# Clips and high parts of two attention units as one operation each, and the pair's normalisation moved between the low parts

**Profiler page.** How to read it: one execution, slowest core, us unless ns; L and a number is a source line. 1 busy time by engine, 2 the same in 40 slices (tenths; PEclk the granted TensorE clock), 3 DMA queues, 4 the chain that set the end, 5 groups by cost and what they waited for, 6 DMA issues and landing times. The chain is left out here.

```text
span 1137.0 us, 33918 instructions
## 1 busy us (share of the span) xinstructions
PE 984.4 (87%) x13359; PEld 715.8 (63%) x13360; DVE 922.9 (81%) x1675; ACT 768.4 (68%) x1156; POOL 173.9 (15%) x166
## 2 busy tenths in 40 slices
PE   2788899998999989889999999986965989999893
PEld 1456566666666656656666666765964767677672
DVE  4799998999999999999899999985942666666662
ACT  3789888888988879788898898773631443434341
POOL 3010000012000001200000100001782222222221
PEclk9999999999999999999999999995556999999997
DMA  6300000300000030000030000025661232222223
GB/s 210 109 2 2 2 2 2 105 2 21 2 2 2 3 105 20 2 2 2 3 118 7 21 2 2 2 83 198 205 205 58 38 47 38 44 40 38 46 38 93
DMA packets 39776, 54.66 MB, mean 48 GB/s; under 512 B 2872, under 2 KB 35632, under 8 KB 39504
## 3 DMA queue, kind: packets, MB, share of 16 engines
q1 hardware_dynamic: 31840, 42.18, 11.8%
q0 software_dynamic: 7232, 9.60, 5.2%
q10 hardware_dynamic: 592, 1.24, 0.3%
HBM read 35.90 MB, written 19.21 MB: 48 GB/s over the span
## 5 line engine op out<-in xcount | busy, mean ns | idle before, releaser
L544 DVE SCALAR_TENSOR_TENSOR space<-space 128x1024 f16<-128x1024 f16 x256 | 316.0, 1237 | 16.1 <-ACT space L403 13.2
L403 ACT ACTIVATE space<-space 128x1024 f16<-128x1024 f32 x256 | 267.6, 1055 | 48.5 <-DVE space L539 48.0
L396 ACT ACTIVATE space<-ps 128x1024 f32<-128x1024 f32 x256 | 248.2, 1023 | 48.1 <-PE ps L772 47.8
L789 PE MATMUL ps<-vals,space 128*128 128x65 f16 x2048 | 203.3, 196 | 0.9 <-DVE space L544 0.7
L791 PE MATMUL ps<-vals_lo,space 128*128 128x64 f16 x2048 | 203.4, 194 | 0.0
L793 PE MATMUL ps<-vals_s,space 128*128 128x65 f16 x2048 | 203.0, 195 | 0.0
L789 PEld LDWEIGHTS ps<-vals,space 128*128 128x128 f16 x2048 | 189.3, 99 | 6.1 <-DVE space L544 1.3
L791 PEld LDWEIGHTS ps<-vals_lo,space 128*128 128x128 f16 x2048 | 188.7, 99 | 5.1
L1122 ACT ACTIVATE w_odd<-ps,b_now 128x128 f32<-128x128 f32 x312 | 89.2, 368 | 150.6 <-PE ps L1348 150.6
L793 PEld LDWEIGHTS ps<-vals_s,space 128*128 128x128 f16 x2048 | 188.8, 98 | 0.0
L539 DVE TENSOR_SCALAR space<-space 128x1024 f32<-128x1024 f32 x256 | 167.7, 687 | 22.3 <-ACT space L396 22.1
(11 more groups left out here) (203 smaller groups left out, 1844.2 us busy)
## 6 DMA issues: line engine op xcount, KB each, us to landing
w_even<-in_L_ffn_fc_w SPq DMA_DIRECT2D x12, 512.0 KB, 4.7
w_odd<-in_L_ffn_fc_w SPq DMA_DIRECT2D x12, 512.0 KB, 5.8
rows_by_expert<-blank SPq DMA_DIRECT2D x4, 1325.0 KB, 11.9
xf<-rows_by_expert SPq DMA_DIRECT2D x39, 132.5 KB, 2.1
w_even<-in_ctx SPq DMA_DIRECT2D x4, 1024.0 KB, 6.6
space<-in_L_ffn_fc_w SPq DMA_DIRECT2D x8, 512.0 KB, 7.3
w_even<-in_x SPq DMA_DIRECT2D x4, 512.0 KB, 7.4
space<-in_L_xattn_Wkv SPq DMA_DIRECT2D x2, 1024.0 KB, 13.2
```

Of the source, the lines that this page charges most:

```text
L396: act.activation(expo[:, u % E_RING], ps[:, bank:bank + 2, :].rearrange("p a b -> p (a b)"), ACT.Exp, scale=DH ** -0.5, bias=math.log(LO_S ...
L403: act.activation(p_hi[:, u % P_RING], expo[:, u % E_RING], ACT.Copy, scale=1 / LO_SCALE).then_inc(hi_done, 1)
L544: dve.scalar_tensor_tensor(out=p_lo[:, u % P_RING], in0=p_hi[:, u % P_RING], scalar=-LO_SCALE, in1=expo[:, u % E_RING], op0=ALU.mult, op1= ...
L789: pe.matmul(o_ps(h, n, OW), p_hi[:, slot, w], vals[:, parity, st, h, 0:OW], start=st == 0 and n == 0, stop=False, skip_group_check=True)
```

**Old kernel.**

| what | value |
|---|---|
| median of 3 runs | 1133.7 us |
| profiled execution, its own time | 1138.76 us |
| its span | 1137.0 us |
| mean granted TensorE clock | 0.938 |
| TensorE busy | 984.4 us (87%) |
| VectorE busy | 922.9 us (81%) |
| ScalarE busy | 768.4 us (68%) |
| GpSimd busy | 173.9 us (15%) |

**Task.**

```python
lat = layernorm(latents); ctx = layernorm(context)
q = heads(lat @ Wq); k, v = heads(split(ctx @ Wkv))
attn = einsum('bhnd,bhsd->bhns', q, k) * scale
attn = clip(attn, -11.0, 11.0)
attn = softmax(attn, axis=-1)
out = einsum('bhns,bhsd->bhnd', attn, v)
return out @ Wo + bo
```

**Change tried.** The two clips of a step become one VectorE operation of 2048 columns, which waits for both exponentials. The two high parts become one ScalarE operation of 2048 columns, which waits for that clip. Both side pieces of a step come ahead of the high part on ScalarE and ahead of the first low part on VectorE (before, one stood between the two). The pair's normalisation moves from the head of the next pair's first step to the pair's own last step, between the two low parts.

```diff
-            def hi(u):
-                act.wait_ge(clip_done, u + 1)
+            def hi_two(u):
+                act.wait_ge(clip_done, u + 2)
                 if u >= P_RING:
-                    act.wait_ge(pv_done, u - P_RING + 1)
-                act.activation(p_hi[:, u % P_RING], expo[:, u % E_RING], ACT.Copy,
-                               scale=1 / LO_SCALE).then_inc(hi_done, 1)
+                    act.wait_ge(pv_done, u - P_RING + 2)
+                e, p = u % E_RING, u % P_RING
+                act.activation(p_hi[:, p:p + 2].rearrange("p r n -> p (r n)"), expo[:, e:e + 2].rearrange("p r n -> p (r n)"),
+                               ACT.Copy, scale=1 / LO_SCALE).then_inc(hi_done, 2)
...
                         side(b, m, j)
-                        if u + LEAD < UNITS_ALL:
-                            hi(u + LEAD)
                         side(b, m, j + 1)
                         if u + LEAD < UNITS_ALL:
-                            hi(u + LEAD + 1)
+                            hi_two(u + LEAD)
...
-            def clip(u):
-                dve.wait_ge(exp_done, u + 1)
-                e = expo[:, u % E_RING]
+            def clip_two(u):
+                dve.wait_ge(exp_done, u + 2)
+                e = expo[:, u % E_RING:u % E_RING + 2]
                 dve.tensor_scalar(e, e, LO_SCALE * math.exp(CLIP), LO_SCALE * math.exp(-CLIP),
-                                  ALU.min, ALU.max).then_inc(clip_done, 1)
+                                  ALU.min, ALU.max).then_inc(clip_done, 2)
...
-                        if j == 0 and pair > 0:
-                            out_norm(pair - 1)
                         if u + LEAD < UNITS_ALL:
-                            clip(u + LEAD)
-                            clip(u + LEAD + 1)
+                            clip_two(u + LEAD)
                         side(b, m, j)
+                        side(b, m, j + 1)
                         if u + LEAD < UNITS_ALL:
                             lo(u + LEAD)
-                        side(b, m, j + 1)
+                        if j == UNITS - 2:
+                            out_norm(pair)
                         if u + LEAD < UNITS_ALL:
                             lo(u + LEAD + 1)
...
-            out_norm(PAIRS - 1)
             attn_lo(PAIRS - 1)
```

More of the change, by code:

```diff
@@ L442, in _ @@
             proj_hi_part(0, 3)
-            hi(0)
             proj_hi_part(0, 4)
-            hi(1)
+            hi_two(0)
             act.wait_ge(blank_done, 1)
@@ L663, in _ @@
             proj_lo_part(0, 2)
-            clip(0)
-            clip(1)
+            clip_two(0)
             proj_lo_part(0, 3)
+            proj_lo_part(0, 4)
             lo(0)
-            proj_lo_part(0, 4)
             lo(1)
```

**Effect.** New time over old: 1.0484, so slower.

The changed kernel takes 1190.94 us (median; 1185.88 to 1192.88) against 1135.03 us before: ratio 1.0484, 95% interval 1.0445 to 1.0523. It is slower by 56 us. The profiled executions have spans of 1188.4 and 1137.0 us, 51 us apart; the execution profiled before was a little slower than the median (1138.76 us).

What follows compares the result with a forecast made beforehand. The prediction took VectorE's fixed order of clip, high part and low part in the attention as the bound. Its terms, 106 - 9 - 38 = +59 us, gave 1192 us, with a range of 1155 to 1214 us.

Steps and rivals of the forecast that it cites:

- The limit: In the attention, the whole +59 us falls on the path, as each step's clip, high and low part follow VectorE's fixed order.
- The uncovered wait: In the attention, VectorE idles while side pieces fail to cover the joint high part: 3.3 us a pair, 106 us over 32.
- The two hand-overs: Between VectorE and ScalarE around the joint high part: some 0.1 us more on top of its 1.95 us.
- The saving on the clip: On VectorE in the attention, one joint clip instead of two saves about 0.07 us a step, 9 us over 128 steps.
- What is given back: Of VectorE's earlier idle time, about 46 us over the attention stage, some 38 us were expected to be absorbed.
- The step that failed: Reason for the 38 us absorbed in the attention: TensorE no longer waits for a late normalisation and exponentials come early.
- The other side: In the attention, earlier normalisation frees TensorE's late turn, side pieces cover most of the high part: about 1105 us; faster 0.12.

**Why the prediction was right, and the one step that was not.**

**The main cause.** The kernel is 56 us slower because of the joint high part. With the new order kept but clips and high parts as operations of 1024 columns, the kernel took 1103.6 us; with the high parts joined as well, 1199.1 us; with the clips joined on top, the changed kernel, 1190.9 us. So the new order by itself gained 32 us against the kernel before (1135.7 us beside it), and the joining took 87 us. In the same three kernels VectorE's idle time ahead of the low parts was 2.9, 109.5 and 110.2 us. The operation itself is no slower than two (1911 ns against 2.00 us for a pair), but no low part starts before all of it is done.

**The limit.** The prediction put the whole loss on the path, because clip, high part and low part of each step follow one another in VectorE's fixed order; and it said that VectorE hardly waited before only because ScalarE made the first high part while VectorE still clipped the second unit and did a side piece. That held. VectorE's waits ahead of clips and low parts came to 8 us in the kernel of 1103.6 us, 24 at 1114.4, 38 before (1135.7), 51 at 1136.0, 110 at 1190.9 and at 1199.1, and 197 at 1291.2. The time less these waits is between 1081 and 1097 us in all seven kernels.

**The uncovered wait.** The prediction had 3.3 us a pair, 106 us in all, left over once the side pieces are taken off the joint high part. It measured 110.2 us, 3.4 us a pair. The four steps of a pair were forecast at 0.9, 1.0, 1.1 and 0.3 us; summed over the trace and divided by the 32 pairs they are 0.87, 1.00, 1.14 and 0.44 us. Single pairs differ: one showed 0.83, 1.43, 1.43 and 0.43 us, and a middle step with one more piece of work showed 0.82 us. The two hand-overs, put at 0.1 us, took 0.08 and 0.03 us.

**The saving on the clip.** Forecast at 0.07 us a step, 9 us; two clips took 1.28 us, the joint one 1.216 us. Joining the clips beside the joint high part lowered VectorE's busy time by 9 us and the median by 8 us (1199.1 to 1190.9 us), though the intervals of the two kernels overlap. The Trainium skill (Perfetto Trace Analysis, "Optimizing Scalar/DVE Operations") puts the overhead of an instruction on SBUF at about 60 ns for VectorE and 93 ns for ScalarE; the traces agree, with 64 ns for the clips and about 90 ns for the high parts (2.00 us for two, 1.91 us for one). The same section says that if these engines "aren't saturated, but are causing bubbles on other engines, breaking up instructions may allow work to be completed sooner". ScalarE here is such an engine, busy for 546 of 640 us before, and the bubble is VectorE's: the trace agrees, as splitting its high part alone in the changed kernel brought the time from 1190.9 to 1136.0 us.

**What is given back.** The prediction took 38 us off, out of some 46 us for which VectorE was idle before (45.8 us in the trace, from the first low part to the last). From 80 to 760 us the changed kernel leaves VectorE idle for 95.4 us, and 94.1 of these are the wait ahead of the low parts; so only about 1 us of the old idle time is left, and some 44 us went. The clips' waits of 22.3 us for the exponentials are among it. The term was about 6 us too small, and with what was measured for each term the sum is 110 - 9 - 44 = +57 us, against 56 us.

**The step that failed** is the reason given for that term: "since TensorE no longer waits for a late normalisation". In the changed kernel TensorE still waits for the normalisation ahead of its turn, and for longer. The first line is from before (80 to 720 us), the second from after (80 to 760 us); each gives the us waited in total, the number of waits and the longest:

```profile
PE ps L817 <- DVE space L552: 37.6, 28, 2.9
```

```profile
PE ps L812 <- DVE space L550: 43.1, 28, 1.9
```

The wait is shorter only where the high parts stay single: 11.4 us with the normalisation moved alone (1114.4 us, a gain of 23 us), 14.3 us with the whole new order (1103.6 us, a gain of 32 us), and 24.6 us with the joint clip beside it (1136.0 us). In the changed kernel the clips stopped waiting because each step has become longer: VectorE's two low parts follow the joint high part for 2.36 us and ScalarE's two exponentials for 1.92 us, so the exponentials are done first, and TensorE has their scores ready (ScalarE's wait for scores fell from 48.1 us to 1.5 us). With the joint high part and two clips the clips' wait was zero as well. The exponentials came early, as was said, but not because of the normalisation. That the term came out near its forecast although its reason failed was luck.

**The other side.** The way to a faster kernel was put at 1105 us: the earlier normalisation frees TensorE and side pieces cover the joint high part. The gain was real, 1103.6 us with the order alone; the cover was not, since two side pieces fill 1.2 us and one 0.6 us of a wait of 2 us.

**The joint clip** was treated as harmless, and beside the joint high part it is. It is not so by itself: with single high parts, joining the clips brought the time from 1103.6 to 1136.0 us, because the first high part then starts 0.6 us later, the exponentials behind it are late, and the clip, which needs both, waits 32.2 us instead of 5.3 us. ScalarE's wait for the clips ahead of its high parts rose from 31.7 to 90.7 us.

**What to carry to other kernels.**

Where two engines hand a tile back and forth, a joint operation makes the receiver wait for all of it: count what the receiver has to do from the end of the sender's input to the end of the sender's operation, and set the shortfall (here 110 us in 128 steps, about 0.86 us a step) against the start-ups saved (here 0.06 and 0.09 us, so 0.15 us a step). A change that bundles an order with a joining should be taken apart: the order was worth 32 us, and the joining cost 87 us on top. Look at which engine a saved start-up belongs to: ScalarE had time to spare, and VectorE, which did not, paid for it.

**What was not expected of the hardware.**

With the high parts joined alone, in the kernel at 1291 us, the granted TensorE clock in the stretch from 80 to 720 us was 0.94, against 0.98 before and 0.99 after the change. Slices of that kernel's attention show it, where TensorE had more gaps than in any other run (it was busy for 525 of these 640 us, against 562 or more in the others):

```profile
PE   2777789888678978777898888888598399999994
...
PEclk9998989999989999998999989998655699999998
```

How much of that kernel's 1291 us is due to the lower clock was not separated. In the changed kernel the clock is no part of the loss: it was 0.99 in the stretch where the time went.
